# The 16-head attention: ScalarE's copy of the weighed outputs moved between a slot's two exponentials, and the sum of both attentions moved to GpSimd for three of four groups

## The chip, the cores and the metric

One Trainium2 chip; the program runs on 8 of its cores. Each core computes one of the eight samples of 512 rows by 128 columns, and reads the other seven only for statistics of the batch at the start. No core waits for another. The metric is device time in microseconds of the slowest core, a median over runs; smaller is better.

## The reference

Four blocks follow each other, each with a residual: an attention without softmax, a mixture of experts, a 16-head attention with two key projections, and two layers of local attention with a feed-forward part. The change lies in the third:

```python
def _L1_attn_ref(x, W_Q, W_K, W_V, W_K_prime, W_O, alpha):
    ...
    scores = jnp.einsum('bhqd,bhkd->bhqk', q, k) / SCALE
    attn = jax.nn.softmax(scores, axis=-1)
    out_std = jnp.einsum('bhqk,bhkd->bhqd', attn, v)
    scores_p = jnp.einsum('bhqd,bhkd->bhqk', q, kp) / SCALE
    attn_p = jax.nn.softmax(scores_p, axis=-1)
    out_p = jnp.einsum('bhqk,bhkd->bhqd', attn_p, v)
    out = alpha * out_std + (1.0 - alpha) * out_p
    out = out.transpose(0, 2, 1, 3).reshape(B, T, C)
    return out @ W_O.T
...
x = x + _layernorm(_L1_attn_ref(_layernorm(x, axis=-1), ...), axis=-1)
```

There are 16 heads of 8 columns, and softmax runs twice, once with the keys k and once with k'.

## The kernel before

The program is written engine by engine: each engine has its own list of instructions, in the order of the code, and waits on semaphores at the places where the code says so. Nothing reorders an engine's list.

The 16 heads are taken in 4 groups of four heads. For each group both softmaxes are computed, which gives 8 *steps* (`s`; the group is `s // 2`, and `a = s % 2` says which softmax). A step is laid out over 8 *bodies* of a loop over `k`, and the loops of all engines run over the same `k`. The time that 8 bodies take is called a *slot* here. In one body:

- TensorE (PE) makes two score tiles of 128x512 from which the row maxima are taken (`scores_for_maxima`, L1374, with three PSUM banks in turn) and, ten bodies behind, two score tiles for the exponentials (`scores_for_exps`, L1400, three banks in turn until late in the stage). It then weighs the values with half a tile row of exponentials (`weigh`, L1412, eight matmuls of four heads, summed up in bank 6).
- VectorE (DVE) takes two row maxima (`maxima`, L1000) straight from PSUM.
- ScalarE (ACT) takes two exponentials of 128x512 (`exps`, L663) from PSUM into `prob`.

Once in a slot come four more things. In body 4 the last half of a step has been weighed, and ACT copies bank 6 to `oT` (L694). In body 5 PE may not start the next step's sum in bank 6 before that copy (`s_oT`). In body 7 PE turns `oT` back (`turn_output`, L1421) and DVE divides by the sums, times alpha (`output`, L1008 and L1010, into `o_nrm`); when both softmaxes of a group are there, DVE also adds them (L1016, into `att`, which is `o_rows`). In body 0 of the next slot PE turns the maxima (`turn_maxima`, a few filling matmuls on zeros of `stir`, L1235, then L1381 and L1384), and ACT copies the result to `q_exp` (`shifts`, L652).

PE's waits in the loop are these: a bank for maxima is free when DVE has reduced what was in it; a bank for exponentials is free when ACT has read what was in it three tiles ago (`s_exp`); a weighing needs its exponentials and, at the start of a step, `s_oT`. GpSimd (POOL) prepares tables ahead of the loop, and then has nothing to do until the norms behind the attention (`rstd`, L516).

ACT's loop before:

```python
if 0 <= e < EXPS:
    exps(e)
if r == 0 and 0 <= s < STEPS:
    shifts(s)
if r == 4 and s >= 1:
    act.wait_ge(s_pv, 8 * s)
    if s >= 2:
        act.wait_ge(s_ops, s - 1)
    act.copy(oT[:, :], ps[:, 6, :]).then_inc(s_oT, 1)
```

`s_pv` counts weighed halves, eight for each step, and `s_ops` the outputs that PE has turned back.

Of the kernel before, what the change touches and what calls it, by code (L numbers as in the profile page):

```python
# [20 lines left out]
ALU = mybir.AluOpType  # L21
# [10 lines left out]
T = N // P  # L32
# [12 lines left out]
G = HEADS // 4  # L45
# [10 lines left out]
def build(nc, x, wl0, gb, bp, gate, ew_a, ew_u, ew_d, wl1, alpha, wqkv, qks, wo, lngb, fw1, fb1, fw2, fb2,  # L56
          c_mat, c_sel, c_band, c_small, c_rot, c_place, out):
    ctx = ExitStack()
    with ctx:
# [3 lines left out]
        def signal(name):  # L63
            return ctx.enter_context(nc.semaphore(name))
# [119 lines left out]
        att = o_rows  # L184
# [98 lines left out]
        s_oT = signal("s_oT")  # L283
        s_ops = signal("s_ops")
        s_onrm = signal("s_onrm")
        s_lout = signal("s_lout")
        l_qkv = signal("l_qkv")
        l_sq = signal("l_sq")
# [178 lines left out]
        def _(pool):  # L467
# [44 lines left out]
            def rstd(k, m=T):  # L512

                dst = ln_rs2 if k in (2, 4) else ln_rs
                pool.wait_ge(s_var, k)
                pool.tensor_tensor(dst[:, 0:m], ln_ve[:, 0:m], half_neg[:, 0:m], ALU.pow).then_inc(s_rstd, 1)  # L516
# [22 lines left out]
                                           .to_broadcast([P, T, H]), ALU.mult)  # L539
            pool.drain().then_inc(c_local, 1)  # L540

            rstd(3)
            rstd(4)

# [43 lines left out]
        def _(act):  # L588
# [62 lines left out]
                act.wait_ge(s_mps, s + 1)  # L651
                act.copy(q_exp[:, s % 2, :], ps[:, 7, :]).then_inc(s_shift, 1)  # L652

            def exps(e):


                w, jp = divmod(e, 2)
                if jp == 0 and w >= 3:
                    act.wait_ge(s_pv, 2 * (w - 2))
                for i in range(2):  # L660
                    m = 2 * e + i
                    act.wait_ge(s_sps, m + 1)
                    act.activation(prob[:, w % 3, 2 * jp + i, :], ps[:, exp_bank(m), :], ACT.Exp,  # L663
                                   scale=HD ** -0.5).then_inc(s_exp, 1)
# [18 lines left out]
                .then_inc(s_vaug, 1)  # L683
            for k in range(BODIES):
                e, s, r = k - EXP_AFTER, k // STEP - 1, k % STEP
                if 0 <= e < EXPS:
                    exps(e)
                if r == 0 and 0 <= s < STEPS:
                    shifts(s)
                if r == 4 and s >= 1:  # L690
                    act.wait_ge(s_pv, 8 * s)
                    if s >= 2:
                        act.wait_ge(s_ops, s - 1)
                    act.copy(oT[:, :], ps[:, 6, :]).then_inc(s_oT, 1)  # L694
            columns(2, xT[:, :])


# [121 lines left out]
        def _(dve):  # L819
# [114 lines left out]
            def rows_ready(tiles):  # L934
                dve.drain().then_inc(s_rows, tiles)
# [67 lines left out]
            def output(s):  # L1003

                g, a = divmod(s, 2)
                dve.wait_ge(s_ops, s + 1)
                o = ps[:, 7, :].rearrange("p (u c) -> p u c", c=32)
                dve.reciprocal(rec[:, :], o[:, :, HD])  # L1008
                dve.drain()
                dve.scalar_tensor_tensor(o_nrm[:, a, :, :], o[:, :, 0:HD], alpha_sb[:, a:a + 1],  # L1010
                                         rec[:, :].unsqueeze(2).to_broadcast([P, T * 4, HD]), ALU.mult, ALU.mult)\
                    .then_inc(s_onrm, 1)
                dve.drain()
                if a == 1:
                    first, second = (o_nrm[:, i, :, :].rearrange("p (t j) d -> p t (j d)", t=T) for i in range(2))
                    dve.tensor_tensor(att[:, :, 32 * g:32 * g + 32], first, second, ALU.add)  # L1016

# [3 lines left out]
            for k in range(BODIES):  # L1021
                s, r = k // STEP - 1, k % STEP
                if k == 1:
                    remainder(KINDS[2])
                if k < EXPS:
                    maxima(2 * k)
                    maxima(2 * k + 1)
                if r == 7 and s >= 1:
                    output(s - 1)
            rows_ready(T)  # L1030
            dve.wait_ge(s_lout, 1)
            residual_norm(3, ps[:, 1, :].rearrange("p (t d) -> p t d", t=T), xb, o_rows, xc, y, s_var, s_rstd, s_rows)
# [742 lines left out]
```

## Time and profile before

| what | before |
|---|---|
| median of 3 runs | 369.24 us (367.92 to 369.9) |
| the profiled execution's own time | 368.12 us |
| its span on the slowest core (7) | 366.6 us; the 8 cores lie between 362.9 and 366.6 us |
| busy in the span | PE 303.2 us (83%), DVE 232.1 us (63%), ACT 177.6 us (48%), POOL 93.3 us (25%) |
| stage of the change | about 85 to 202 us from the span's start |

The profile is one execution, on the slowest core; times of events count from the span's start. The busy share of PE is no measure of how hard it works, since its matmuls overlap and it is also kept busy with filling matmuls. What counts in the stage of the change is which engine waits for which, in one slot, and whether that wait is on the way to the stage's end.

### The profile page before, as it was taken

How to read it: one execution, taken by the hardware profiler on the slowest of the kernel's cores; microseconds unless marked ns; L12 is line 12 of the kernel's file. 1: busy time of each engine (PE TensorE's matmuls, PEld its weight loads, DVE VectorE, ACT ScalarE, POOL GpSimd, SP SyncE). 2: the span in 40 equal slices, each digit the busy share in tenths (PEclk: the TensorE clock that was granted, in tenths of full speed). 3: DMA queues.
4: the chain of work that ended last, by engine and by line, in shares of the span. 5: the costliest groups of instructions: out<-in, count | busy, mean ns of one | idle time of the engine just before them, and what ended most of it. 6: DMA issues, size and time to landing. Idle time of an engine off the chain costs nothing.

```text
span 366.6 us, 6038 instructions; the slowest of 8 cores (362.9 to 366.6 us)
## 1 busy us (share of the span) xinstructions
PE 303.2 (83%) x2231; PEld 168.6 (46%) x2231; DVE 232.1 (63%) x627; ACT 177.6 (48%) x357; POOL 93.3 (25%) x98
## 2 busy tenths in 40 slices
PE   0898889999999999999999978575878967776882
PEld 0674445534444444444433434344756634455642
DVE  3832753386898888898800578868334985765333
ACT  1633042114088778877875034665263661766210
POOL 1712257080000000000000117536220566263000
PEclk9999999999999999999999999899689996997867
DMA  7994000001320000000000011100000111000000
GB/s 200 309 323 162 0 1 3 1 0 34 105 79 0 3 0 2 2 0 3 2 0 2 1 25 34 29 2 16 2 0 2 29 29 31 14 2 2 1 14 15
DMA packets 7085, 13.53 MB, mean 37 GB/s; under 512 B 1952, under 2 KB 3104, under 8 KB 6928
## 3 DMA queue, kind: packets, MB, share of 16 engines
q1 hardware_dynamic: 6624, 12.58, 12.1%
q10 hardware_dynamic: 432, 0.57, 0.5%
q8 instruction: 17, 0.28, 0.3%
q14 instruction: 12, 0.10, 0.1%
HBM read 9.08 MB, written 0.26 MB: 25 GB/s over the span
## 4 chain that ended last, share of the span: by engine, by line
PE 56%; DVE 14%; ACT 10%; issue 10%; DVEq 4%; POOL 2%; POOLq 2%; DMA 1%; ACTq 0%
PE ps L1412 9%; PE ps L1374 7%; PE ps L1235 7%; PE ps L1400 4%; ACT l_p L765 4%; PE ps L1504 3%; PE ps L1599 3%; PE ps L1573 3%; PE ps L1319 3%; PE ps L1545 2%; PE ps L1533 2%; PE ps L1332 2%; POOLq L479 2%; PE ps L1421 1%; ACT arena L663 1%
## 5 line engine op out<-in xcount | busy, mean ns | idle before, releaser
L1000 DVE TENSOR_REDUCE mx<-ps 128x1 fp32r<-128x512 f32 x128 | 80.7, 686 | 12.0 <-PE ps L1374 11.7
L663 ACT ACTIVATE arena<-ps 128x512 f32<-128x512 f32 x128 | 69.7, 598 | 18.8 <-PE ps L1400 17.0
L1235 PE MATMUL ps<-calm 128*128 128x512 bf16 x223 | 61.0, 392 | 0.7 <-DVE ln_ve L830 0.7
L516 POOL TENSOR_TENSOR ln_rs<-ln_ve,small 128x2 f32<-128x2 f32 (+1 forms) x10 | 8.3, 825 | 182.8 <-DVE ln_ve L830 136.3
L1412 PE MATMUL ps<-arena,v_aug 128*32 128x256 f32 x512 | 40.3, 390 | 3.2 <-ACT oT L694 3.2
L765 ACT ACTIVATE l_p<-ps,l_nb,l_sc 128x128 f32<-128x128 f32 x64 | 23.4, 468 | 25.3 <-DVE l_nb L1135 25.2
L1235 PEld LDWEIGHTS ps<-calm 128*128 128x128 bf16 x223 | 19.9, 102 | 30.0 <-issue 12.8
L1374 PE MATMUL ps<-kk,q_max 32*128 32x512 f32 x128 | 33.2, 494 | 0.0
L548 POOL TENSOR_TENSOR rn<-ssq,small 128x8 f32<-128x8 f32 x16 | 26.0, 1641 | 20.8 <-DVE ssq L1090 20.8
L1504 PE MATMUL ps<-wqkv_sb,hT 128*128 128x512 f32 x48 | 27.0, 648 | 3.2 <-ACT hT L705 1.8
L1400 PE MATMUL ps<-q_exp,kk 32*128 32x512 f32 x128 | 27.3, 407 | 0.0
L1545 PE MATMUL ps<-mats,l_p 128*128 128x128 f32 x64 | 12.4, 327 | 16.3 <-POOL l_p L562 10.9
L562 POOL TENSOR_TENSOR l_p<-l_p,l_rec 128x512 f32<-128x512 f32 x16 | 16.6, 1042 | 29.5 <-DVE l_rec L1143 29.5
L1374 PEld LDWEIGHTS ps<-kk,q_max 32*128 32x128 f32 x128 | 13.1, 181 | 23.0 <-DVE mx L1000 18.2
L1412 PEld LDWEIGHTS ps<-arena,v_aug 128*32 128x32 f32 x512 | 10.5, 108 | 24.7 <-ACT arena L663 16.1
L1514 PE MATMUL ps<-mats,arena 128*128 128x128 f32 x64 | 9.9, 280 | 9.1 <-DVE arena L1119 8.7
L1545 PEld LDWEIGHTS ps<-mats,l_p 128*128 128x128 f32 x64 | 8.6, 166 | 19.1 <-POOL l_p L562 15.3
L755 ACT COPY arena<-ps 128x512 f32<-128x512 f32 x16 | 9.6, 603 | 14.1 <-PE ps L1545 14.1
L1400 PEld LDWEIGHTS ps<-q_exp,kk 32*128 32x128 f32 x128 | 14.9, 183 | 3.3 <-ACT arena L663 2.6
L1132 DVE TENSOR_REDUCE l_mx<-ps 128x4 f32<-128x512 f32 x16 | 11.0, 687 | 8.3 <-PE ps L1533 8.3
L979 DVE TENSOR_TENSOR hid<-ps,act_h 128x512 f32<-128x512 f32 x10 | 6.8, 690 | 14.0 <-ACT act_h L638 14.0
L1599 PE MATMUL ps<-xT,fw_sb 128*128 128x256 f32 (+1 forms) x48 | 14.4, 445 | 0.4 <-DVE hid L1064 0.4
(240 smaller groups left out, 507.6 us busy)
## 6 DMA issues: line engine op xcount, KB each, us to landing
arena<-x SPq DMA_DIRECT2D x4, 448.0 KB, 9.5
arena<-arena SPq DMA_DIRECT2D x14, 128.0 KB, 2.3
wqkv_sb<-wqkv SPq DMA_DIRECT2D x1, 1536.0 KB, 16.2
kk<-near SPq DMA_DIRECT2D x14, 64.0 KB, 2.1
fw_sb<-fw SPq DMA_DIRECT2D x1, 682.0 KB, 15.4
wa_sb<-ew_a SPq DMA_DIRECT2D x1, 640.0 KB, 10.0
wd_sb<-ew_d SPq DMA_DIRECT2D x1, 640.0 KB, 12.0
arena<-c_rot SPq DMA_DIRECT2D x1, 512.0 KB, 11.4
```

The source lines that it names most:

```text
L548: pool.tensor_tensor(rn[:, t, c, :], ssq[:, c, :], half_neg[:, 0:LH], ALU.pow)\
L562: pool.tensor_tensor(l_p[:, e:LH:2, :], l_p[:, e:LH:2, :], l_rec[:, e:LH:2].unsqueeze(2).to_broadcast([P, PAIRS, P]), ALU.mult)\
L663: act.activation(prob[:, w % 3, 2 * jp + i, :], ps[:, exp_bank(m), :], ACT.Exp, scale=HD ** -0.5).then_inc(s_exp, 1)
L765: last = act.activation(l_p[:, h, :], ps[:, 3 + e, a * P:(a + 1) * P], ACT.Exp, bias=l_nb[:, h:h + 1], scale=l_sc[:, t % 2, h:h + 1])
L1000: dve.tensor_reduce(mx[:, s % 2, qt, c:c + 1], ps[:, 3 + n % 3, :], AX.X, ALU.max, negate=True).then_inc(s_amax, 1)
L1235: pe.matmul(ps[:, bank, :], calm[:, 0:P], calm[:, :], start=True, stop=True)
L1374: pe.matmul(ps[:, 3 + n % 3, :], q_max[r, g, qt * P:(qt + 1) * P], kk[r, g, a, :], start=True, stop=True).then_inc(s_aps, 1)
L1400: pe.matmul(ps[:, exp_bank(m), :], kk[r, g, a, kt * P:(kt + 1) * P], q_exp[r, a, :], start=True, stop=True).then_inc(s_sps, 1)
L1412: last = pe.matmul(ps[32 * j:32 * j + 32, 6, half], v_aug[:, kt, 4 * (s // 2) + j, :], prob[:, w % 3, j, half], start=(kt == 0 and h == 0) ...
L1504: pe.matmul(ps[:, c, :], hT[:, t * P:(t + 1) * P], wqkv_sb[:, l, c, :], start=True, stop=True).then_inc(l_qkv, 1)
L1545: last = pe.transpose(ps[:, 5 + e, a * P:(a + 1) * P], l_p[:, 2 * a + e, :], ident)
L1599: last = pe.matmul(ps[0:m, up_bank[h] + c % 2, H2 * a:H2 * a + H2], fw1_sb[:, l, w:w + m], xT[:, H2 * h:H2 * h + H2], start=True, stop=True)
```

## The change

Two things are changed. On ACT the copy to `oT` becomes a function `weighed`, and in body 4 it is called from inside `exps`, between the body's two exponentials, where it had been behind both. On DVE the sum of the two softmaxes stays for the last group alone; for groups 0 to 2 POOL makes it, when `s_onrm` says that both parts are there, and counts it in a new semaphore `s_att`, for which DVE waits ahead of overwriting `o_nrm` at the start of a group, and once behind the loop. DVE's drain behind the division stays for the last group alone too.

```diff
--- before.py
+++ after.py
@@ -283,6 +283,7 @@
         s_oT = signal("s_oT")
         s_ops = signal("s_ops")
         s_onrm = signal("s_onrm")
+        s_att = signal("s_att")
         s_lout = signal("s_lout")
         l_qkv = signal("l_qkv")
         l_sq = signal("l_sq")
@@ -539,6 +540,11 @@
                                            .to_broadcast([P, T, H]), ALU.mult)
             pool.drain().then_inc(c_local, 1)
 
+            for g in range(G - 1):
+                pool.wait_ge(s_onrm, 2 * g + 2)
+                first, second = (o_nrm[:, i, :, :].rearrange("p (t j) d -> p t (j d)", t=T) for i in range(2))
+                pool.tensor_tensor(att[:, :, 32 * g:32 * g + 32], first, second, ALU.add).then_inc(s_att, 1)
+
             rstd(3)
             rstd(4)
 
@@ -651,7 +657,14 @@
                 act.wait_ge(s_mps, s + 1)
                 act.copy(q_exp[:, s % 2, :], ps[:, 7, :]).then_inc(s_shift, 1)
 
-            def exps(e):
+            def weighed(s):
+
+                act.wait_ge(s_pv, 8 * (s + 1))
+                if s >= 1:
+                    act.wait_ge(s_ops, s)
+                act.copy(oT[:, :], ps[:, 6, :]).then_inc(s_oT, 1)
+
+            def exps(e, done=None):
 
 
                 w, jp = divmod(e, 2)
@@ -659,6 +672,8 @@
                     act.wait_ge(s_pv, 2 * (w - 2))
                 for i in range(2):
                     m = 2 * e + i
+                    if i == 1 and done is not None:
+                        weighed(done)
                     act.wait_ge(s_sps, m + 1)
                     act.activation(prob[:, w % 3, 2 * jp + i, :], ps[:, exp_bank(m), :], ACT.Exp,
                                    scale=HD ** -0.5).then_inc(s_exp, 1)
@@ -683,15 +698,13 @@
                 .then_inc(s_vaug, 1)
             for k in range(BODIES):
                 e, s, r = k - EXP_AFTER, k // STEP - 1, k % STEP
+                done = s - 1 if r == 4 and s >= 1 else None
                 if 0 <= e < EXPS:
-                    exps(e)
+                    exps(e, done)
+                elif done is not None:
+                    weighed(done)
                 if r == 0 and 0 <= s < STEPS:
                     shifts(s)
-                if r == 4 and s >= 1:
-                    act.wait_ge(s_pv, 8 * s)
-                    if s >= 2:
-                        act.wait_ge(s_ops, s - 1)
-                    act.copy(oT[:, :], ps[:, 6, :]).then_inc(s_oT, 1)
             columns(2, xT[:, :])
 
 
@@ -1004,14 +1017,16 @@
 
                 g, a = divmod(s, 2)
                 dve.wait_ge(s_ops, s + 1)
+                if s >= 2 and a == 0:
+                    dve.wait_ge(s_att, g)
                 o = ps[:, 7, :].rearrange("p (u c) -> p u c", c=32)
                 dve.reciprocal(rec[:, :], o[:, :, HD])
                 dve.drain()
                 dve.scalar_tensor_tensor(o_nrm[:, a, :, :], o[:, :, 0:HD], alpha_sb[:, a:a + 1],
                                          rec[:, :].unsqueeze(2).to_broadcast([P, T * 4, HD]), ALU.mult, ALU.mult)\
                     .then_inc(s_onrm, 1)
-                dve.drain()
-                if a == 1:
+                if a == 1 and g == G - 1:
+                    dve.drain()
                     first, second = (o_nrm[:, i, :, :].rearrange("p (t j) d -> p t (j d)", t=T) for i in range(2))
                     dve.tensor_tensor(att[:, :, 32 * g:32 * g + 32], first, second, ALU.add)
 
@@ -1027,6 +1042,7 @@
                     maxima(2 * k + 1)
                 if r == 7 and s >= 1:
                     output(s - 1)
+            dve.wait_ge(s_att, G - 1)
             rows_ready(T)
             dve.wait_ge(s_lout, 1)
             residual_norm(3, ps[:, 1, :].rearrange("p (t d) -> p t d", t=T), xb, o_rows, xc, y, s_var, s_rstd, s_rows)
```

Three places show how the lists of the engines change. First ACT, around the copies of two neighbouring slots. `arena<-ps` is an exponential into `prob`, `q_exp<-ps` the turned maxima; the words in brackets are the semaphores that a row waits for. Before:

```order
L663 ACTIVATE arena<-ps 128x512 [waits s_sps,s_pv]
L663 ACTIVATE arena<-ps 128x512 [waits s_sps] x3
L663 ACTIVATE arena<-ps 128x512 [waits s_sps,s_pv]
L663 ACTIVATE arena<-ps 128x512 [waits s_sps]
L694 COPY oT<-ps 128x512 [waits s_ops,s_pv]
L663 ACTIVATE arena<-ps 128x512 [waits s_sps] x2
L663 ACTIVATE arena<-ps 128x512 [waits s_sps,s_pv]
```

and now:

```order
L678 ACTIVATE arena<-ps 128x512 [waits s_sps,s_pv]
L678 ACTIVATE arena<-ps 128x512 [waits s_sps] x3
L678 ACTIVATE arena<-ps 128x512 [waits s_sps,s_pv]
L665 COPY oT<-ps 128x512 [waits s_ops,s_pv]
L678 ACTIVATE arena<-ps 128x512 [waits s_sps] x3
L678 ACTIVATE arena<-ps 128x512 [waits s_sps,s_pv]
```

The copy has moved ahead of one exponential, so that three of them stand behind it in a row where two stood before. The last copy of the stage, behind all exponentials, stays where it was.

Second DVE, around the outputs of steps 1 and 2 (`rec<-ps` and `o_nrm<-ps,alpha_sb,rec` are the division, `o_rows<-o_nrm` the sum of both softmaxes). Before:

```order
L1008 RECIPROCAL rec<-ps 128x16 [waits s_ops]
L1010 SCALAR_TENSOR_TENSOR o_nrm<-ps,alpha_sb,rec 128x128
L1016 TENSOR_TENSOR o_rows<-o_nrm 128x4x32
L1000 TENSOR_REDUCE mx<-ps 128x1 [waits s_aps,s_mps]
L1000 TENSOR_REDUCE mx<-ps 128x1 [waits s_aps] x15
L1008 RECIPROCAL rec<-ps 128x16 [waits s_ops]
```

and now:

```order
L1023 RECIPROCAL rec<-ps 128x16 [waits s_ops]
L1025 SCALAR_TENSOR_TENSOR o_nrm<-ps,alpha_sb,rec 128x128
L1013 TENSOR_REDUCE mx<-ps 128x1 [waits s_aps,s_mps]
L1013 TENSOR_REDUCE mx<-ps 128x1 [waits s_aps] x15
L1023 RECIPROCAL rec<-ps 128x16 [waits s_att,s_ops]
```

The sum is gone from this place, and the next division waits for `s_att` too.

Third POOL, behind its tables for the local layers, before:

```order
L536 TENSOR_TENSOR rot<-arena,qks_sb 128x4x32 x2
L533 TENSOR_TENSOR rot<-arena,qks_sb 128x256
L536 TENSOR_TENSOR rot<-arena,qks_sb 128x4x32 x2
L516 TENSOR_TENSOR ln_rs<-ln_ve,small 128x4 [waits s_var] x2
L548 TENSOR_TENSOR rn<-ssq,small 128x8 [waits l_ss] x2
```

and now:

```order
L537 TENSOR_TENSOR rot<-arena,qks_sb 128x4x32 x2
L534 TENSOR_TENSOR rot<-arena,qks_sb 128x256
L537 TENSOR_TENSOR rot<-arena,qks_sb 128x4x32 x2
L546 TENSOR_TENSOR o_rows<-o_nrm 128x4x32 [waits s_onrm] x3
L517 TENSOR_TENSOR ln_rs<-ln_ve,small 128x4 [waits s_var] x2
L554 TENSOR_TENSOR rn<-ssq,small 128x8 [waits l_ss] x2
```

Three sums stand ahead of the norms behind the attention. The lists of PE and of the DMA queue are the same before and now.

## Rows read from the trace of the kernel before

**Rows 1.** The cores: span and mean granted TensorE clock.

```profile
core 1: 362.9 us, clock 0.960
core 7: 366.6 us, clock 0.947
```

**Rows 2.** Core 7, one slot: length, busy time (instructions) by engine, clock, DMA share, GB/s.

```profile
core 7: us, PE busy (x) PEld busy (x) DVE busy (x) ACT busy (x) POOL busy (x), PEclk, DMA share, GB/s
137.60:149.90 12.30, 11.77 (x109) 5.41 (x109) 10.69 (x19) 9.65 (x20) 0.00 (x0) 1.00 0.00 1
```

**Rows 3.** Waits between 104 and 182 us: total us, times, longest us.

```profile
DVE mx L1000 <- PE ps L1374: 7.9, 15, 1.1
...
PE ps L1412 <- ACT oT L694: 3.2, 6, 0.5
```

**Rows 4.** The chain of waits in the stage: start us, us, what.

```profile
128.30 0.49 ACT oT L694
...
140.62 0.48 ACT oT L694
```

**Rows 5.** Timeline of one slot: start, us, engine, line, operation [idle before <-releaser].

```profile
139.41 0.64 PE L1412 MATMUL ps<-arena,v_aug 128*32 128x256 f32 x8
139.53 1.09 ACT L663 ACTIVATE arena<-ps 128x512 f32<-128x512 f32 x2 [0.21 <-PE ps L1400]
...
140.51 0.59 ACT L694 COPY oT<-ps 128x512 f32<-128x512 f32 x1
140.97 1.12 ACT L663 ACTIVATE arena<-ps 128x512 f32<-128x512 f32 x2
...
141.24 0.64 PE L1412 MATMUL ps<-arena,v_aug 128*32 128x256 f32 x8 [0.53 <-ACT oT L694]
...
142.15 0.40 PE L1400 MATMUL ps<-q_exp,kk 32*128 32x512 f32 x2
142.34 2.52 DVE L1000 TENSOR_REDUCE mx<-ps 128x1 fp32r<-128x512 f32 x4 [0.55 <-PE ps L1374]
```

**Rows 6.** Timeline of the last two copies of the stage.

```profile
189.60 0.64 PE L1412 MATMUL ps<-arena,v_aug 128*32 128x256 f32 x8
...
190.31 0.59 ACT L694 COPY oT<-ps 128x512 f32<-128x512 f32 x1
...
191.14 0.64 PE L1412 MATMUL ps<-arena,v_aug 128*32 128x256 f32 x8
...
197.87 1.93 PE L1412 MATMUL ps<-arena,v_aug 128*32 128x256 f32 x32
199.88 0.59 ACT L694 COPY oT<-ps 128x512 f32<-128x512 f32 x1 [1.35 <-PE ps L1412]
```

**Rows 7.** Timeline of DVE in a slot with the sum and in the next one.

```profile
133.47 0.29 DVE L1016 TENSOR_TENSOR o_rows<-o_nrm 128x128 f32<-128x128 f32 x1
133.68 1.28 DVE L1000 TENSOR_REDUCE mx<-ps 128x1 fp32r<-128x512 f32 x2
135.50 6.29 DVE L1000 TENSOR_REDUCE mx<-ps 128x1 fp32r<-128x512 f32 x10 [0.55 <-PE ps L1374]
...
147.82 2.53 DVE L1000 TENSOR_REDUCE mx<-ps 128x1 fp32r<-128x512 f32 x4 [0.68 <-PE ps L1374]
```

**Rows 8.** POOL's operation of the sum's shape, by forms: xcount | busy us, mean ns.

```profile
L536 POOL TENSOR_TENSOR rot<-arena,qks_sb 128x128 f32<-128x128 f32 x8 | 3.5, 470 | 0.0
```

**Rows 9.** Timelines of POOL and DVE in the local layers, where they meet.

```profile
250.09 3.25 POOL L548 TENSOR_TENSOR rn<-ssq,small 128x8 f32<-128x8 f32 x2 [1.09 <-DVE ssq L1090]
253.31 1.26 POOL L557 TENSOR_TENSOR arena<-wa_sb 128x512 f32<-128x512 f32 x1
...
242.23 0.69 DVE L1119 TENSOR_TENSOR arena<-arena,rn 128x512 f32<-128x512 f32 x1
...
251.28 0.68 DVE L1132 TENSOR_REDUCE l_mx<-ps 128x4 f32<-128x512 f32 x1
...
253.34 1.78 DVE L1119 TENSOR_TENSOR arena<-arena,rn 128x512 f32<-128x512 f32 x1 [0.29 <-issue]
```

## The prediction

> **What bounds the kernel now.** I began with the spans of the cores and their clock [rows 1], to see how far one execution speaks for the others. Core 7 is the slowest, 366.6 us, and core 1 the quickest, 362.9 us; their mean clocks differ too, 0.947 against 0.960. I then looked for the loss in the stage that the change touches. In one slot there [rows 2] the granted clock is 1.00, TensorE's upper level, 2.4 GHz. PE is busy 11.77 of 12.30 us, DVE 10.69, ACT 9.65 and POOL not at all. So PE and DVE set the pace together, ACT has 2.65 us to spare in a slot, and POOL is free.
>
> The waits in this stage [rows 3] name the loss: PE's weighing waits for ACT's copy to `oT` six times, 3.2 us in all, 0.53 us each; DVE waits for PE's score tiles 15 times, 7.9 us. The chain of waits [rows 4] runs through that copy in every slot, at 128.30 and again at 140.62 us: one slot is 12.32 us long.
>
> The timeline of one such slot [rows 5] shows why PE waits. PE's last eight weighing matmuls of the step start at 139.41 and take 0.64 us, so bank 6 is complete at 140.05. ACT has two exponentials in its list first (from 139.53), and the copy starts at 140.51, 0.46 us after its input was there. It ends at 141.10, and PE starts the next step's sum at 141.24, 0.14 us later, after an idle 0.53 us. DVE then runs dry for 0.55 us until 142.34. DVE's gap is the copy of PE's gap: 0.53 us of each slot is lost on both pacing engines, for an order on ACT.
>
> **The copy, moved ahead of one exponential.** How soon can it start behind the first exponential alone? ACT's side: the pair of exponentials takes 1.09 us and one takes 0.59, so ACT's next instruction starts 0.50 us after the first, at 140.03. PE's side: bank 6 is complete at 140.05, and the semaphore has to travel. The last two copies of the stage waited for PE rather than for ACT [rows 6]: the weighing ended at 190.24 (189.60 + 0.64) and the copy began at 190.31, 0.07 later; it ended at 199.80 and the copy began at 199.88, 0.08 later. So the copy will start at about 140.13 instead of 140.51, 0.38 us earlier, and PE's weighing at 140.86 instead of 141.24. About 0.15 us of PE's wait stays, the copy's own time less the work that PE has meanwhile.
>
> **The exponential that is moved behind it.** The change adds a wait for `s_pv` in the middle of a body, and behind it stand one exponential of that body, then the two of body 5. In [rows 5] ACT starts the next instruction 0.46 us after a copy (140.51 to 140.97). The delayed exponential then starts at 140.59 instead of 140.03, the next at 141.09. Who waits for them? A score bank is used again three tiles later: the first score tile of body 6 needs the delayed exponential, the second the one after it. That one ends at 141.69 (0.60 us), and 0.14 us on, as for the copy, PE may go: 141.83. PE made those two tiles from 142.15 on [rows 5]; 0.38 us earlier is 141.77 for the first and some hundredths later for the second. The two meet within 0.06 us: PE may lose some hundredths of a microsecond, and hardly more. The weighings of bodies 6 and 7 need exponentials that end well before. I take 0.36 us for a slot instead of 0.38.
>
> Does the gain stay in the slot? DVE was through with its ten maxima when it ran dry [rows 5], so it can start 0.36 of its 0.55 us earlier; behind that, PE and DVE keep their distances. ACT still has 9.65 us of work in a slot that becomes 11.96 us long.
>
> **How many slots.** There are eight copies. Six made PE wait [rows 3]. The seventh, at 190.31 [rows 6], already starts as soon as the weighing ends, and PE's next weighing at 191.14 comes 0.24 us after its end at 190.90: no gain. Its delayed exponential comes about a microsecond later than now, but there five banks take turns, so nobody asks for it sooner than three bodies on. The eighth stands behind all exponentials and isn't moved. So six slots by 0.36 us: **2.2 us**.
>
> **The sum moved to POOL.** DVE loses an addition of 0.29 us in three slots [rows 7]. In a slot with the sum DVE starts its run of ten maxima at 135.50, in the next slot, which has none, at 147.82: 12.32 us apart, one slot exactly, and both times it had been waiting for PE (0.55 and 0.68 us). PE's work around turning outputs and maxima covers the addition, so taking it away is worth nothing; the third of them lies behind the last maximum, where DVE has nothing else to do. The same holds for the drain that goes. The last group's sum, which is on the path to the end, stays on DVE.
>
> POOL's addition costs about 0.47 us, by tables of the same shape [rows 8]. POOL stands idle there [rows 2]; behind its new wait are only the norms after the attention. DVE's wait for `s_att` at the start of a group comes a slot after the addition was released, 12 us against 0.47 us, and the one behind the loop still later: nothing. The Trainium skill, "GPSIMD Engine Reference", section 4.1 (Engine selection), speaks against the move: an elementwise addition belongs on VectorE, GpSimd being about twice as slow with two inputs. The trace has 0.47 against 0.29 us, 1.6 times. If the additions lay on the path, the rule would take 3 x 0.29 = 0.9 us (my estimate by that page) off the gain and leave 1.3; by the rows they don't.
>
> **The sum.** The profiled execution took 368.12 us, 1.5 us around its span of 366.6; less 2.2 us it is 365.9. The median of the runs, 369.24 us, is 1.1 us above it, so the forecast is 369.24 - 2.2 = **367.0 us**. What the unknown costs could make of it stands with the rivals.
>
> **Rivals.**
>
> *All of the wait goes.* If PE's end as modelled is late and the semaphore comes earlier than I read it, all of 0.53 us goes in each slot: 3.2 us, 366.0 us. For it speaks only that the ends of matmuls are modelled; against it that the copy's 0.59 us must fit behind the weighing. Chance 0.10.
>
> *The exponentials come late and PE waits for banks instead.* If the wait ends ACT's overlap, each instruction behind it takes its whole 0.59 us: copy 140.13, exponentials 140.72 and 141.31, the latter ending at 141.90; PE goes at 142.04 instead of 142.15, and of 0.38 us about 0.11 is left. Six slots: 0.7 us, 368.5 us. Against it: ACT started 0.46 us after the copy in [rows 5], and the two exponentials' scores are there long before. Chance 0.15.
>
> *POOL's addition blocks DVE.* In [rows 9] a DVE addition of two tensors in SBUF took 1.78 us where POOL began an operation just before it (253.31 and 253.34), against 0.69 us without one. Two of POOL's three additions fall beside maxima. If each holds DVE for 0.47 us, 0.9 us goes back: 367.9; if for 1.09 us, as in that row, 2.2 us: 369.2. Against it: a maximum of local scores that reads PSUM, at 251.28, took 0.68 us inside an operation of POOL that ran from 250.09 to 253.34 [rows 9], the time that such maxima have anyway; the attention's maxima read PSUM too. Chance 0.08. The Trainium skill, "SBUF — State Buffer", section "Who interferes with whom", has a lock on a port that both engines share, and says that VectorE's reductions on Trainium2 don't ask for it; by that rule this rival gives 367.0 us like the forecast.
>
> *Slower: the wait in the list costs ACT a whole instruction.* The copy starts d behind the weighing's end. Before, d was 0.46 us. If ACT must run empty and take up again, so that d is 0.08 + 0.59 = 0.67 us, PE waits 0.21 us longer in each of six slots, 1.3 us; in the seventh the copy ends at 191.50 and PE, 0.14 us on, goes at 191.64 instead of 191.14, 0.5 us. Together 1.8 us: 371.0 us. It decides at d = 0.46 us. Against it: d was 0.07 us at 190.31, in the midst of exponentials [rows 6]. Chance 0.05.
>
> **How the numbers follow.** The forecast has the rest, 0.62. The three runs of before lie 1.3 us below to 0.7 us above their median, and the slowest core's clock differs from the others' [rows 1], so a median can stray by about a microsecond either way. That, with the first rival, gives 365.4 at the low end, and with the dear ends of the second and third 369.0 at the high end; the fourth is left out. What can be told from no change is about 0.5%, 1.85 us, so "faster" begins below 367.4. Of the forecast's chance about three quarters fall there (0.46), all of the first rival (0.10) and a little of the second (0.02): 0.58. Slower by as much: the fourth rival and a bit of the third, 0.07. The same: 0.35.
>
> **What would show it.** In the profile after, the copy should start 0.1 us or less after the weighing's end, the wait of the weighing for the copy fall from 0.53 to about 0.15 us, and a slot from 12.32 to about 11.96 us. DVE's gap behind it should be about 0.2 us. DVE's maxima should keep their duration beside POOL's three additions, and no wait for `s_att` should appear. I am wrong if score tiles now wait 0.2 us or more for exponentials in body 6, if the slot stays at 12.3 us, or if the stage ends 2 us earlier and the time doesn't follow.

## The result, and the profile after

The changed kernel takes 365.69 us (median of 8 runs, 364.75 to 366.53) against 369.18 us (8 runs, 367.62 to 371.22) for the kernel before, timed beside it: a ratio of 0.9906, 95% interval 0.9878 to 0.9933. That is 3.5 us less; forecast were 2.2 us less, 367.0 us. The profiled execution took 366.53 us. In some executions the cores of one die, or of both, have a lower granted clock and take some per cent longer; such executions are left out of the ratios, and such cores out of the traces that are read, so that some texts below name fewer than eight cores.

The spans of the cores, for [rows 1]:

```profile
core 1: 360.6 us, clock 0.951
core 2: 364.4 us, clock 0.947
...
core 6: 364.0 us, clock 0.947
core 7: 360.6 us, clock 0.966
```

One slot of the attention on core 2, the slowest, for [rows 5]: start, duration, engine, line, operation, idle time before and its releaser. L1428 weighs (L1412 before), L665 is the copy (L694), L678 an exponential (L663), L1416 makes score tiles for exponentials (L1400).

```profile
140.39 0.64 PE L1428 MATMUL ps<-arena,v_aug 128*32 128x256 f32 x8
140.50 0.60 ACT L678 ACTIVATE arena<-ps 128x512 f32<-128x512 f32 x1 [0.20 <-PE ps L1416]
...
141.10 0.59 ACT L665 COPY oT<-ps 128x512 f32<-128x512 f32 x1
...
141.58 2.24 ACT L678 ACTIVATE arena<-ps 128x512 f32<-128x512 f32 x4
141.83 0.64 PE L1428 MATMUL ps<-arena,v_aug 128*32 128x256 f32 x8
...
142.73 0.49 PE L1416 MATMUL ps<-q_exp,kk 32*128 32x512 f32 x2
143.15 0.64 PE L1428 MATMUL ps<-arena,v_aug 128*32 128x256 f32 x8
```

The weighing ends at 141.03 (140.39 + 0.64) and the copy starts 0.07 us later; in [rows 5] it was 0.46. From one weighing to the next it is now 1.44 us (140.39 to 141.83), and was 1.83 (139.41 to 141.24): 0.39 less. The copy has left the list of waits between 104 and 182 us, but the wait has not gone: the list shows nothing under 0.15 us. The copy ends at 141.69 (141.10 + 0.59) and the weighing starts 0.14 us later, as far behind it as in [rows 5], with PE idle for 0.13 to 0.14 us in all six slots; about 0.15 was predicted. DVE's wait behind it, 0.55 us before, is 0.14 to 0.15 us in these slots and has mostly left the list in the same way, so that DVE is shown waiting for PE 8 times instead of 15. The weighing's weight loads (PEld) wait for exponentials, 0.4 us at most (0.8 before). For [rows 3]:

```profile
PEld ps L1428 <- ACT arena L678: 9.5, 29, 0.4
...
DVE mx L1013 <- PE ps L1390: 6.1, 8, 1.1
```

In the chain of waits, where [rows 4] had the copy in every slot, these pieces stand in its place:

```profile
141.83 0.64 PE ps L1428 x8
142.47 0.44 PE ps L1390 x2
142.90 0.32 PE ps L1416 x2
```

The last of them, 0.32 us where the same piece takes 0.23 us before, is the predicted hold at the second score tile of body 6. Behind the waiting weighing it was 1.23 us to the next one (141.24 to 142.47 before); it is 1.32 now (141.83 to 143.15), so the late exponentials cost 0.09 us, where up to 0.06 were allowed for. From the first score tile to the start of the last copy, which I call the stage, it is 113.06 to 113.22 us on the eight cores instead of 115.15 to 115.21: **2.05 us less**, of 2.2 predicted. Counted from the first score tile the first copy comes 0.38 us earlier (30.75 to 30.79 us for 31.14 to 31.19), five slots are 0.34 us shorter (11.96 to 12.00 for 12.30 to 12.36), and the one to the seventh copy is 0.05 us longer (12.88 for 12.84).

The sums on POOL, and DVE with a sum's place in its list, for [rows 7] and [rows 8]:

```profile
133.98 0.35 DVE L1025 SCALAR_TENSOR_TENSOR o_nrm<-ps,alpha_sb,rec 128x128 f32<-128x128 f32 x1
134.25 1.28 DVE L1013 TENSOR_REDUCE mx<-ps 128x1 fp32r<-128x512 f32 x2
136.47 9.07 DVE L1013 TENSOR_REDUCE mx<-ps 128x1 fp32r<-128x512 f32 x14 [0.94 <-PE ps L1390]
```

```profile
134.41 0.46 POOL L546 TENSOR_TENSOR o_rows<-o_nrm 128x128 f32<-128x128 f32 x1 [50.06 <-DVE o_nrm L1025]
```

DVE takes up its maxima 0.27 us behind the output, with neither drain nor sum, and then waits 0.94 us for PE: the time gained there is idle time, as predicted. The maxima beside POOL's sum keep their 0.64 us each (1.28 for two). The copy that the forecast gave nothing got nothing: the seventh still waits for PE.

```profile
189.98 0.59 ACT L665 COPY oT<-ps 128x512 f32<-128x512 f32 x1 [0.48 <-PE ps L1428]
```

That explains 2.05 of the 3.5 us. The rest lies **behind the last copy**, which I call the tail, where the change moved nothing. [Rows 9] had shown the place without my following it up: the scaled keys of the local layer (L1119, now L1135), which started 0.03 us behind POOL's rows of the queries after an unexplained 0.29 us and took 1.78 us. After the change, on core 1:

```profile
250.87 0.69 DVE L1135 TENSOR_TENSOR arena<-arena,rn 128x512 f32<-128x512 f32 x1
251.20 1.50 POOL L563 TENSOR_TENSOR arena<-wa_sb 128x512 f32<-128x512 f32 x1
251.62 0.65 PE L1530 MATMUL ps<-mats,arena 128*128 128x128 f32 x4 [1.47 <-DVE arena L1135]
...
256.99 0.29 DVE L1184 TENSOR_TENSOR x_in<-x_in,ps 128x128 f32<-128x128 f32 x1 [2.97 <-PE ps L1589]
```

No gap stands ahead of the scaled keys; they start 0.33 us before POOL's rows and take 0.69 us, and now POOL takes longer (1.50 for 1.26 us). PE, which waits for the keys, goes on sooner.

### The profile page after: what moved, and what is told of

It is laid out like the page before. It is cut to its first block, busy times and chain, and to the rows that moved or that the text cites. A ratio compares the mean times of both kernels' runs of the same rounds, so it can differ in the third digit from the quotient of the medians.

```text
span 364.0 us, 6018 instructions; the slowest of 8 cores (360.6 to 364.4 us)
## 1 busy us (share of the span) xinstructions
PE 301.3 (83%) x2214; PEld 170.1 (47%) x2231; DVE 230.9 (63%) x624; ACT 178.2 (49%) x357; POOL 95.1 (26%) x101
## 4 chain that ended last, share of the span: by engine, by line
PE 57%; DVE 14%; issue 10%; ACT 9%; DVEq 4%; POOL 2%; POOLq 2%; DMA 1%; ACTq 0%
PE ps L1428 10%; PE ps L1390 7%; PE ps L1251 6%; PE ps L1416 5%; ACT l_p L778 4%; PE ps L1615 3%; PE ps L1520 3%; PE ps L1589 3%; PE ps L1335 3%; PE ps L1561 3%; PE ps L1348 2%; PE ps L1549 2%; POOLq L480 2%; PE ps L1437 1%; PE ps L1624 1%
## 5 line engine op out<-in xcount | busy, mean ns | idle before, releaser
L678 ACT ACTIVATE arena<-ps 128x512 f32<-128x512 f32 x128 | 69.5, 597 | 15.7 <-PE ps L1416 14.2
L1251 PE MATMUL ps<-calm 128*128 128x512 bf16 x206 | 56.6, 391 | 2.5 <-issue 1.6
L1428 PE MATMUL ps<-arena,v_aug 128*32 128x256 f32 x512 | 40.3, 390 | 0.8
L1416 PE MATMUL ps<-q_exp,kk 32*128 32x512 f32 x128 | 27.6, 411 | 0.0
L546 POOL TENSOR_TENSOR o_rows<-o_nrm 128x128 f32<-128x128 f32 x3 | 1.4, 458 | 97.1 <-DVE o_nrm L1025 97.1
L1561 PE MATMUL ps<-mats,l_p 128*128 128x128 f32 x64 | 13.2, 342 | 14.9 <-POOL l_p L568 9.2
L1428 PEld LDWEIGHTS ps<-arena,v_aug 128*32 128x32 f32 x512 | 10.5, 108 | 21.9 <-issue 11.6
L1561 PEld LDWEIGHTS ps<-mats,l_p 128*128 128x128 f32 x64 | 9.7, 181 | 17.8 <-POOL l_p L568 13.8
L1416 PEld LDWEIGHTS ps<-q_exp,kk 32*128 32x128 f32 x128 | 15.4, 183 | 3.5 <-ACT arena L678 2.5
L1615 PE MATMUL ps<-xT,fw_sb 128*128 128x256 f32 (+1 forms) x48 | 15.5, 471 | 0.4 <-DVE hid L1080 0.4
```

What stands on the lines that cost most here:

```text
L1251: pe.matmul(ps[:, bank, :], calm[:, 0:P], calm[:, :], start=True, stop=True)
L1416: pe.matmul(ps[:, exp_bank(m), :], kk[r, g, a, kt * P:(kt + 1) * P], q_exp[r, a, :], start=True, stop=True).then_inc(s_sps, 1)
L1428: last = pe.matmul(ps[32 * j:32 * j + 32, 6, half], v_aug[:, kt, 4 * (s // 2) + j, :], prob[:, w % 3, j, half], start=(kt == 0 and h == 0) ...
L1561: last = pe.transpose(ps[:, 5 + e, a * P:(a + 1) * P], l_p[:, 2 * a + e, :], ident)
L1615: last = pe.matmul(ps[0:m, up_bank[h] + c % 2, H2 * a:H2 * a + H2], fw1_sb[:, l, w:w + m], xT[:, H2 * h:H2 * h + H2], start=True, stop=True)
```

## The experiments

**The two halves alone.** The kernel before with ACT's half of the change only:

```diff
+            def weighed(s):
+                act.wait_ge(s_pv, 8 * (s + 1))
...
                 for i in range(2):
+                    if i == 1 and done is not None:
+                        weighed(done)
```

> ScalarE's copy moved as in the change; the sums and drains stay on VectorE as before. Theory 1 (the copy's place gives all of the stage's gain): a slot of 12.00 to 12.03 us against 12.32 before and 12.00 in the changed kernel, the stage from the first score tile for maxima to the last copy 113.1 to 113.4 us on every core (before 115.2, changed 113.1), the time 2 to 3.5 us under before. Rival (the sums and drains taken from VectorE count now that TensorE waits less): slots with the sum 0.1 to 0.3 us longer than those without, the stage 113.6 us or more.

Measured: ratio 0.9963 (0.9914 to 1.0012), some 1.4 us less, where 2 to 3.5 were expected. The slots are 11.97 to 12.01 us and the stage 113.04 to 113.18 us on all cores, as with the whole change; in the tail the scaled keys take 1.78 us on all eight cores. And the changed kernel with ACT's order of before, so that only the sums and drains have moved:

```diff
-            def exps(e, done=None):
+            def exps(e):
...
-                    if i == 1 and done is not None:
-                        weighed(done)
...
+                if r == 4 and s >= 1:
+                    act.wait_ge(s_pv, 8 * s)
...
+                    act.copy(oT[:, :], ps[:, 6, :]).then_inc(s_oT, 1)
```

> The sums moved to GpSimd and the drains gone as in the change; ScalarE's copy stays where it was. Theory 1: a slot of 12.30 to 12.32 us, the stage 115.1 to 115.2 us, the time within 0.3% of before. Rival: the stage at 114.6 us or less, or the time lower by 1 us or more, which would be the part of the gain that the six slots don't show.

Measured: ratio 0.9982 (0.9933 to 1.0031). On four cores the stage is 115.13 to 115.26 us, unchanged, and the scaled keys take 0.69 us. So the halves are separate in the trace: the copy's place makes the stage, and POOL's half, worth nothing in the stage, changes the tail. In time the halves alone give 1.4 and 0.7 us and not 3.5 together; with intervals 3.6 us wide that is no contradiction, but it is no confirmation either.

**The copy ahead of both exponentials.** One number in the changed kernel:

```diff
-                    if i == 1 and done is not None:
+                    if i == 0 and done is not None:
```

> The changed kernel with the copy ahead of both exponentials of its body instead of between them. Theory 1 (what holds TensorE behind the copy is the exponentials that ScalarE delivers late, by the banks): the copy starts no earlier (it waits for the weighing), the first exponential comes about 1.06 us later, and TensorE's second score tile of body 5, which needs that bank, waits some 0.9 us: a slot of 12.8 to 13.0 us, the stage about 118 us, the time 2 to 3 us over before. Rival (late exponentials are covered, only the copy counts): a slot of 12.0 us, the same time as the changed kernel.

Measured: 401 to 425 us in six runs, far above what was expected, and no core of any of them under 377 us. Three slots of core 7: length, busy time of PE, PEld, DVE, ACT and POOL (instructions), granted clock, DMA share, GB/s.

```profile
core 7: us, PE busy (x) PEld busy (x) DVE busy (x) ACT busy (x) POOL busy (x), PEclk, DMA share, GB/s
116.07:136.22 20.15, 19.55 (x109) 7.60 (x108) 11.24 (x19) 9.65 (x19) 0.00 (x0) 0.57 0.01 1
157.62:175.38 17.76, 17.66 (x109) 7.42 (x110) 10.42 (x18) 9.66 (x18) 0.00 (x0) 0.65 0.00 0
192.68:205.49 12.81, 12.22 (x109) 5.50 (x110) 10.62 (x19) 9.66 (x19) 0.00 (x0) 1.00 0.01 2
```

At a clock of 1.00 a slot lasts 12.81 us, as expected. But on most cores most slots lasted 17 to 21 us, at clocks like the two first of these. Right behind an exponential is the right place for the copy; ahead of both, ACT stands empty before it (0.84 us) and PE behind it.

**Is the tail's gain tied to the time at which the tail begins?** The changed kernel with 2 us of idle matmuls on PE, whose results nobody uses, ahead of the last turning of outputs:

```diff
                 if r == 7 and s >= 1:
+                    if s == STEPS:
+                        stir(5, 13)
                     pe.wait_ge(*free)
```

> The changed kernel with 13 filling matmuls ahead of the last turning of outputs, so that what follows the attention starts about 2 us later, as in the kernel before. The change was worth 3.5 us in the runs and only 2.05 us in the stage. Theory 1 (the rest comes with when the local layers start, by the TensorE clock that they are granted): the time of before, 369.2 us, and spans of the slowest core behind the last copy like before, 164 to 167 us. Rival (the rest is chance of the slowest core's clock, or comes from the moved sums): 2 us over the changed kernel, 367.7 us, spans behind the last copy of 162.5 to 165 us.

Measured: ratio 0.9971 (0.9943 to 0.9999), 2.4 us above the change, and the tail keeps what is new in it: scaled keys 0.69 us on all cores. The spans behind the last copy, 163.8 to 166.6 us, hold 1.9 us of idle matmuls, which the expected ranges had left out; without these they are 161.8 to 164.7 us, and 161.9 to 164.9 with the change. So the tail's gain isn't tied to the time at which it begins.

**DVE's list.** What the two kernels' DVE have differently behind the copy is only the number of instructions that came before: the change takes seven drains and three additions out and puts four waits in, six fewer. "Issue" is idle time in which an engine waits for nothing that the profile shows. Numbered from the start of DVE's list, drains and waits included, the gaps of 0.2 us and more that the trace puts down to it stand, in the tail of the kernel before and of the copy alone, ahead of numbers 432, 557, 684 and 812. After the change one such gap is left, and it stands ahead of number 684 again, which is another instruction now. The next runs move the list by drains in the loop, where DVE waits for PE in any case (N is 6, 5, 2 and, later, 4):

```diff
                     .then_inc(s_onrm, 1)
+                if s < N:
+                    dve.drain()
                 if a == 1 and g == G - 1:
                     dve.drain()
```

Six drains, so that every later instruction has its number of before, with the sums still on POOL:

> The change with six drains put back into DVE's list inside the attention loop, so that from there on every instruction of DVE has the number in its list that it has in the kernel before; the sums stay on POOL. Theory A (the place of an instruction in DVE's list sets where its issue gaps fall: in the kernel before and with the copy alone they stand at numbers 432, 557, 684 and 812): the gaps come back at the same instructions as before (0.22 us ahead of the third residual's first instruction, which starts 8.06 us after the last copy instead of 7.75; 0.29 ahead of the scaled keys; 0.28 ahead of a rotated half; 0.42 ahead of the last aggregate), the scaled keys start behind POOL's rows of the queries and take 1.78 us instead of 0.69, the stage of the attention stays at 113.1 us and the time is that of the change plus 1.5 to 2 us, 367.2 to 367.7 us. Theory B (the tail was shortened because the sums left DVE, wherever its instructions stand): tail as with the change, scaled keys 0.69 us, time 365.5 to 366.0 us.

Measured: ratio 0.9959 (0.9924 to 0.9994), about 367.7 us by the kernel before's 369.18, as theory A had it. On core 4:

```profile
252.60 1.26 POOL L563 TENSOR_TENSOR arena<-wa_sb 128x512 f32<-128x512 f32 x1
252.62 1.78 DVE L1137 TENSOR_TENSOR arena<-arena,rn 128x512 f32<-128x512 f32 x1 [0.29 <-issue]
...
254.46 1.09 PE L1532 MATMUL ps<-mats,arena 128*128 128x128 f32 x8 [2.91 <-DVE arena L1137]
...
259.29 0.29 DVE L1186 TENSOR_TENSOR x_in<-x_in,ps 128x128 f32<-128x128 f32 x1 [3.21 <-PE ps L1591]
```

PE waits for the keys 2.91 us instead of 1.47. The gap ahead of the third residual, the one behind this attention, is back as well (0.22 us; its first instruction 8.06 us after the last copy on all eight cores, against 7.75 with the change), and the other two:

```profile
207.05 0.35 DVE L859 SCALAR_TENSOR_TENSOR o_rows<-ps,ln_mv,xb 128x128 f32<-128x128 f32 x1 [0.22 <-issue]
```

> As the run with six drains put back, but five: every instruction of DVE behind the loop stands one place earlier. Theory A: number 557 is now the reduction behind the scaled keys, so these start without a gap, ahead of POOL's rows, and take 0.69 us; the gap at 432 stands ahead of the residual's second instruction and the one at 812 between the two last aggregates. One drain then is worth the whole meeting: 1.0 to 1.4 us less than with six, time 366.0 to 366.7 us. Theory B: the two runs are equal within 0.2 us. Rival C (the meeting is hidden by PE, and only the gaps themselves count): 0.3 us less than with six at most, though the scaled keys take 0.69.

Measured: ratio 0.9960 (0.9933 to 0.9988), the same as with six. My reckoning of the place was off by one: the gap still stood ahead of the scaled keys, now number 556. With six drains 556 is the wait for a semaphore that stands ahead of them; so the piece begins at 556. The residual's start had gone back to 7.75 us, and no time followed that can be told.

```profile
250.87 1.26 POOL L563 TENSOR_TENSOR arena<-wa_sb 128x512 f32<-128x512 f32 x1
250.90 1.78 DVE L1137 TENSOR_TENSOR arena<-arena,rn 128x512 f32<-128x512 f32 x1 [0.29 <-issue]
```

> The change with two drains put back: every instruction of DVE behind the loop stands four places earlier than in the kernel before, two later than in the change. Theory A: numbers 432, 557, 684 and 812 are now a drain, a reduction that waits for ACT, a maximum that waits for PE and an instruction that waits for POOL, so no gap of over 0.2 us is left behind the last copy, the 0.43 us ahead of the biases near 304 us with it: the change less up to 0.4 us, 365.2 to 365.7 us. Theory B and the view that a gap only takes the place of a later wait: as the change, 365.7 us.

Measured: too few comparable runs for a ratio; spans of 359.4 to 363.1 us on the eight cores, against 360.6 to 364.4 with the change. The gap at 684 was gone, as expected, but one of 0.43 us stood at number 556, ahead of a reciprocal, where I had expected none.

**The copy alone with four instructions fewer.** The kernel before with ACT's half, the sums left on DVE, and the drain kept only where a sum follows:

```diff
-                dve.drain()
                 if a == 1:
+                    dve.drain()
```

> The kernel before with ACT's half of the change alone (sums on DVE, as in the first run), and without the drains behind the outputs of the first attention of each group: four instructions fewer in DVE's list ahead of the tail. Theory A: stage 113.1 us, scaled keys 0.69 us, no gap of over 0.2 us behind the last copy, time as the change or 0.4 us under it: 365.2 to 365.8 us, and POOL's sums are worth nothing in themselves. Theory B (the sums on POOL carry the tail's gain): as the copy alone, 367.4 us, scaled keys 1.78 us.

Measured: ratio 0.9874 (0.9817 to 0.9931). The copy alone gave 0.9963; with four drains fewer in DVE's list it is at least as good as the whole change. On core 2, scaled keys and POOL's rows, the gap at 556, and the second addition to the residual:

```profile
251.78 0.69 DVE L1126 TENSOR_TENSOR arena<-arena,rn 128x512 f32<-128x512 f32 x1
252.10 1.49 POOL L557 TENSOR_TENSOR arena<-wa_sb 128x512 f32<-128x512 f32 x1
...
253.68 0.18 DVE L1150 RECIPROCAL l_rec<-l_sum 128x4 f32<-128x4 f32 x1 [0.43 <-issue]
...
256.62 0.29 DVE L1175 TENSOR_TENSOR x_in<-x_in,ps 128x128 f32<-128x128 f32 x1 [1.71 <-PE ps L1580]
```

So POOL's sums are worth nothing in themselves. What may stand behind the gap, a view of this kernel's DMA queues suggests: between 253 and 255 us core 2 of this kernel has a single transfer, and it belongs to a queue of instructions (by windows of 0.1 us it starts at 254.3, 0.6 us behind the gap's end). The columns are packets, MB and share of the engines:

```profile
q14 instruction: 1, 0.01, 1.4%
```

In the kernel before such a packet of 0.01 MB follows three gaps of core 7 too: at 208.5 behind 207.94, at 253.7 and again at 254.0 behind 253.34, at 362.3 behind 361.66. In the traces of all kernels but that of the copy ahead of both exponentials there are 188 gaps of 0.2 us and more put down to "issue" behind the last copy, and behind the end of each a packet starts within 0.5 to 1.0 us. The view doesn't tell whose list a packet carries, so that the gap is DVE's wait for its own instructions is likely, not shown.

**One drain fewer still, and POOL moved instead of DVE.** With four drains number 556 is the instruction behind the scaled keys:

> The change with four drains put back, one fewer than the run with five, in which the gap still stood ahead of the scaled keys (number 556 there): the piece of DVE's list then begins at number 556, not 557. Theory A with that place: 556 is now the reduction behind the scaled keys, these start without a gap, ahead of POOL's rows, and take 0.69 us instead of 1.78; this one drain is worth 1.0 to 1.5 us against five and six drains, 365.7 to 366.2 us beside the 367.2 of five. Rival C (PE hides the meeting): within 0.3 us of five drains, though the scaled keys take 0.69.

Measured: no ratio; on four cores the scaled keys take 0.69 us, and the tail lasts 161.6 to 163.2 us, against 162.4 to 166.3 with five drains. The last run of this kind keeps all six drains and the gap, and holds POOL back:

```diff
-                pool.tensor_tensor(rn[:, t, c, :], ssq[:, c, :], half_neg[:, 0:LH], ALU.pow)\
-                    .then_inc((l_rnq, l_rnk)[c], 1)
+                m = LH // 2 if (l, t, c) == (0, T - 1, 0) else LH
+                for a in range(0, LH, m):
+                    last = pool.tensor_tensor(rn[:, t, c, a:a + m], ssq[:, c, a:a + m], half_neg[:, 0:m], ALU.pow)
+                last.then_inc((l_rnq, l_rnk)[c], 1)
```

> The change with six drains put back (DVE's list as in the kernel before, gap of 0.29 us ahead of the scaled keys), and POOL's inverse norms of the queries of the first layer's last tile cut in two halves, so that its rows of the queries start some 0.4 us later. If the 1.78 us come from POOL's rows having started first (by 0.03 us), the scaled keys now start first, with their gap, and take 0.69 us, POOL's rows behind them 1.4 to 1.5 us, and the run is 0.7 to 1.3 us faster than with six drains alone. If the gap itself or something that comes with the new piece of the list makes the instruction slow, it takes 1.78 us again and the time is that of six drains.

Measured: no ratio; of six cores core 1 shows

```profile
251.63 0.69 DVE L1139 TENSOR_TENSOR arena<-arena,rn 128x512 f32<-128x512 f32 x1 [0.29 <-issue]
251.94 1.50 POOL L565 TENSOR_TENSOR arena<-wa_sb 128x512 f32<-128x512 f32 x1
...
257.38 0.29 DVE L1188 TENSOR_TENSOR x_in<-x_in,ps 128x128 f32<-128x128 f32 x1 [2.97 <-PE ps L1593]
```

The gap is there, and yet 0.69 us: what makes the keys slow is that POOL starts first, not the gap. The gap only decides who is first. The tail lasts 163.1 to 163.6 us on the six cores, and 162.8 to 167.0 with six drains alone.

The last two runs, the change once more and two drains once more, gave no ratio either:

> The changed kernel as it is, beside the other kernels of this call: 365.5 to 366.0 us, its one large gap of 0.43 us at number 684 behind the last copy.

> The kernel with two drains put back once more, since its first call gave few runs that can be compared: under the change by the gap at number 684 that it lacks, 0.2 to 0.8 us, 365.0 to 365.5 us. If the gap at 684 only takes the place of a later wait: equal to the change within 0.2 us.

Measured: spans of 360.4 to 362.9 us for the change (four cores) and 360.4 to 363.3 us with two drains (eight). The four comparable executions with two drains, from both runs, took 363.7 to 365.4 us, where the change has a median of 365.69, but no comparable execution of the change was timed beside them. So that 0.4 us more can be had from the gap at 684 isn't shown.

**What the meeting costs.** From the first to the second addition to the local residual, the stretch that holds it, on all cores read:

| kernels | cores | scaled keys, us | first to second addition, us |
|---|---|---|---|
| POOL first: before, copy alone, six and five drains | 32 | 1.78 to 1.79 | 11.04 to 11.67, 24 of them from 11.65 |
| DVE first: the change and the other runs, without that of the copy ahead of both exponentials | 58 | 0.69 | 9.46 to 10.77 |

No core of one row reaches the other. On the slowest core it is 0.9 us: 11.65 us at a clock of 0.83 before (core 7), 10.74 at 0.84 with the change (core 2). The same comes of core 4 with six drains, 11.66 us at 0.84, against core 1 with the change, 10.76 at 0.85. But the other eight cores with POOL first, six of them of the kernel before, need 11.04 to 11.33 us, all at about 0.85: at like clocks the meeting costs 0.3 to 0.9 us, and the mean clock of the stretch doesn't tell which. The clock adds to it: with DVE first some cores run this stretch at 1.00, in 9.47 us. Four windows, of core 4 with six drains and core 1 of the kernel before, and of cores 1 and 3 with the change (columns as above, the clock is the third number from the end):

```profile
247.63:259.29 11.66, 7.16 (x92) 6.18 (x93) 7.78 (x17) 5.62 (x13) 7.18 (x6) 0.84 0.02 5
```

```profile
248.04:259.17 11.13, 7.41 (x92) 6.27 (x93) 7.78 (x16) 5.72 (x13) 7.18 (x6) 0.85 0.02 5
```

```profile
246.23:256.99 10.76, 7.35 (x92) 6.17 (x93) 6.84 (x17) 5.54 (x13) 7.45 (x6) 0.85 0.02 5
247.61:257.08 9.47, 6.07 (x92) 4.88 (x93) 6.83 (x16) 5.53 (x13) 7.45 (x6) 1.00 0.02 6
```

## Why the prediction was right, and where not

- **The copy.** Right in mechanism and nearly in size. It starts 0.07 us behind the weighing (0.08 predicted), weighings come 0.39 us closer (0.38), and the late exponentials take back 0.09 us (0.02 to 0.06): 0.34 us for a slot instead of 0.36. The six gains are the first copy's 0.38 and five slots' 0.34 each; less the 0.05 us of the seventh they make 2.03 of the stage's 2.05 us, predicted 2.2.
- **The rivals on ACT and on PE's banks** fell: the whole wait didn't go, the exponentials were not 0.2 us late, and the wait cost ACT no instruction.
- **DVE's gap behind the copy** was to shrink to about 0.2 us. It is 0.14 to 0.15 us in the six slots, at or below the views' limit, so that the timeline shows 14 maxima in one run.
- **The sum moved to POOL, "worth nothing".** Right in the stage: 115.2 us with it alone. Wrong for the kernel, and this is the step that failed. I priced the instructions that went by their own time and by what covers it, and not by what their leaving does to the places of all later ones. In the tail six places fewer took the gap off the scaled keys, DVE came before POOL, and 1.78 us became 0.69. With the list put back (six drains) the changed kernel loses this gain, 0.9959 against 0.9906; with four drains fewer the copy alone has it, 0.9874 against 0.9963.
- **POOL's addition blocking DVE** was a rival on the wrong pair of instructions. The blocking in [rows 9] is real, but the change didn't add a meeting, it took one away. The rule that the prediction cited, the Trainium skill, "SBUF — State Buffer", section "Who interferes with whom", agrees with both: the maxima, which read PSUM, keep their time beside POOL's sum; the keys, with two inputs in SBUF, and POOL's rows block each other, and the later one pays, DVE 1.78 for 0.69 us, POOL 1.50 for 1.26.
- **The sum.** Stage 2.05 us, the third residual's earlier start 0.31 us (8.06 to 7.75), the meeting 0.9 us on the slowest core: 3.3 of 3.5 us. That they add up so well is in part luck. The copy alone brought 1.4 us of its 2.05, the moved sums alone 0.7 of 1.2 us, the list put back took 2.0 us, and with five drains the residual's 0.31 us brought no time that can be told. The remaining 0.2 us is of the size of the other gaps' shift (0.28 and 0.42 us gone, 0.43 new), and not settled.
- **The range.** 365.69 us lies near the low end of the stated 365.4 to 369.0 us, and that too is luck: what is missing to 367.0 us came from a term that was put at nothing, while the low end stood for all of the wait going, which it didn't.

What stays open is how the clock divides this. Over the recorded executions the mean span of a core is 364.3 us before (beside the first four experiments) and 361.7 with the change, 2.6 us less, where the slowest core gained 3.5. With the copy alone it fell to 363.6, though every core's stage was 2.05 us shorter: the tail of the same instructions lasted 164.7 to 167.2 us in its profile, and 162.5 to 166.7 in that of the kernel before, at a mean granted clock of 0.953 over its executions against 0.957. Why the falls of the clock lie worse there no run shows.

## What to carry over

A change in an engine's list is also a change of place for all that follows: where a profile shows a gap put down to "issue" ahead of an instruction on the path, count its place, and see what the edit moves there. Such a gap need not be long to matter; 0.3 us decided which of two engines came first where they block each other, and that cost the slowest core 0.9 us. Before a gain is put down to the part that was meant to bring it, put the list's length back by empty instructions in a place that waits anyway.

## What the runs showed of the hardware

- Gaps on DVE of 0.2 to 0.43 us stand at fixed places of its list, behind the copy at 432, 556, 684 and 812, whatever instruction stands there (0.22, 0.29, 0.28 and 0.42 us before); where the instruction waits for something else they can't be seen. These numbers leave out four accumulator reads between the first two places, which the trace records as instructions of their own; with them the places are 128 apart throughout, and on every core read a gap of 0.35 to 0.39 us stands behind a drain that is 256 places ahead of the first. A packet of the instruction queue follows 0.5 to 1.0 us later. The Trainium skill, "Runtime: NRT & Kernel Launch", section "Instruction fetch mechanics", has instructions refilled in blocks of 256 and the cost of a boundary mostly hidden. Here the places are half as far apart, and the cost showed.
- An operation of DVE that began 0.02 to 0.03 us behind one of POOL took 1.78 us; begun 0.32 to 0.33 us ahead of it, 0.69, and POOL's then 1.50 instead of 1.26 us. Coming second costs DVE 1.09 us and POOL 0.24.
- Moving one copy so that PE waits longer in each slot, 12.81 us instead of 12.00 at full clock, came with a fall of the granted clock to 0.57 and 0.65 in the midst of the attention and slots of 17 to 21 us, where [rows 2] has 1.00. Here 0.8 us more per slot came with slots 5 to 9 us longer.
